# A deeper ring for the dense weights, chunk events in another order, expert weights in more homes, and z stores issued by ScalarE

### What is the reference?

```python
Qn, Kn, Vn = (_layernorm(a, ln1_g, ln1_b) for a in (Q, K, V))      # Q = layernorm(x); K, V = context, 154 rows
q, k, v = split_heads(Qn @ wq), split_heads(Kn @ wk), split_heads(Vn @ wv)   # 16 heads of 64
out = einsum(einsum(l2norm(q), l2norm(k)), v)
y = Q + out @ wo + bo
x = x + tanh(g_xattn) * (y + gelu(_layernorm(y, ln2_g, ln2_b) @ w1 + b1) @ w2 + b2)     # 512 -> 2048 -> 512
z = _layernorm(x)
Sm = swapaxes(softmax(z @ Wg.T), 1, 2)
G, I = top_k(Sm, 256)
out = G * (gelu(z[I] @ W1[e] + b1[e]) @ W2[e] + b2[e])             # 8 experts
x = x + tanh(g_ffn) * scatter_add(zeros, I, out)
```

### What was edited?

The ring of raw dense weights has four tiles instead of three, and dense pieces 8 to 15 use eight tiles of their own in the memory of the raw output weight (`wo_raw`), free once its products are done. One piece is split in each slot of phase 0, before the slot's events, instead of two in each odd slot. In the prologue the store of the second combined weight (WP1) is cut in three, and the norm and first split of chunk 1 are done earlier. In the dense phases `d` comes one slot earlier, the later `a` events have slots of their own, N and Q stand elsewhere, and the store of z is an event of ScalarE, one slot after the turn of z. In the expert phases each group of weights is split in two halves (up, down) with slots of their own, homes are named one by one (w: dense weights' place, r: ring, x, z, q: other memory), and the searches and lists move by some slots.

```diff
-DENSE_RING = 3
+DENSE_RING = 4
@@ FRONT
-... G3 w2 w3 w4 w5 r2 r3")
+... G3 n0 w2 w3 w4 w5 a0 r2 r3")
@@ conversions
+    def group(e, m, home, used, g, up, down=None):
+        order.append((e, m, home))
+        for half, slot in enumerate((up, up if down is None else down)):
+            at.setdefault((g + slot // SLOTS, slot % SLOTS), []).append((len(order) - 1, half))
...
+    group(0, 7, ("w", 7), (0, 4), g, 10, 13)
+    group(1, 4, ("x", 0), (1,), g, 15, 17)
+    group(1, 5, ("z", 0), (1,), g, 20, 21)
+    group(1, 6, ("q", 0), (1,), g, 32, 33)
...
+    homes = [("w", m) for m in range(GROUPS)] + [("r", k) for k in range(MW_RING)]
+    for n in range(GROUPS * (len(ITEMS) - HALVES)):
+        i, m = HALVES + n // GROUPS, n % GROUPS
+        group(ITEMS[i][0], m, homes[(n + 3) % len(homes)], (i,), DENSE + i - 1, 24 + 4 * m)
@@ phase_events
         for j in range(4):
             put((6, 12, 17, 23)[j], ("Z", g - 1, j))
             put((7, 13, 18, 24)[j], ("e", g - 1, j))
+            put((8, 14, 19, 25)[j], ("zs", g - 1, j))
             put(ROUTE[j], ("L", g - 1, j))
+    if g + 1 < DENSE:
+        put(5, ("a", g + 1, 1))
...
-            for off, name in ((0, "a"), (2, "B"), (2, "C"), (4, "d"), ((8, 7, 7, 8)[j], "F"), ((11, 10, 10, 11)[j], "g")):
+            for off, name in ((2, "B"), (2, "C"), ((4, 3, 3, 4)[j], "d"), ((8, 7, 7, 8)[j], "F"), ((11, 10, 10, 11)[j], "g")):
...
+    if g + 1 < DENSE:
+        put(11, ("a", g + 1, 2))
+        put(16, ("a", g + 1, 3))
@@ load_dense
-                if i < DENSE_RING:
-                    sp.wait_ge(kv_done, KV["t", i] + 1)
+                at = dense_at(i)
+                if at >= DENSE_RING:
+                    sp.wait_ge(pe_kv, KV["W", CT + at - DENSE_RING] + 1)
+                elif i >= DENSE_RING:
+                    sp.wait_ge(dn_lo, max(k for k in range(i) if dense_at(k) == at) + 1)
                 else:
-                    sp.wait_ge(dn_lo, i - DENSE_RING + 1)
-                sp.dma_start(dense_view(i), dense[i][0]).then_inc(s_dn[i % DENSE_RING], 16)
+                    sp.wait_ge(kv_done, KV["t", i] + 1 if i < 3 else KV["c", 2] + 1)
+                sp.dma_start(dense_view(i), dense[i][0]).then_inc(s_dn[at], 16)
@@ SyncE, ScalarE
-                            store_z(*i)
                             turn_z(*i)
...
+            def store_z(c, j):
+                act.wait_ge(z_lo, 4 * c + j + 1)
+                at = row0(c % HALF, j)
+                act.dma_start(z_rows[c // HALF][at:at + P, :], z_parts(c, j)).then_inc(s_zst[j % 2], 16)
@@ phase loop of ScalarE (of VectorE alike, with dense_lo)
+                    if g == 0 and p + 6 < len(dense):
+                        dense_hi(p + 6)
                     for e in PLAN[g][p]:
                         event(e)
-                    if g == 0 and p % 2 == 1:
-                        for i in (p + 5, p + 6):
-                            if i < len(dense):
-                                dense_hi(i)
```

More of the change, by code:

```diff
@@ L95, in prologue_schedule @@
             out.append((e[0], int(e[1:])))
-        elif e[0] in "ru":
+        elif e[0] in "rua":
             out.append((e[0], 1, int(e[1:])))
+        elif e[0] == "n":
+            out += [("N", 1, int(e[1:])), ("Q", 1, int(e[1:]))]
         else:
@@ L108, in conversions @@
 def conversions():
[L111 to L123, removed]
+    order, at, use = [], {}, {}
@@ L131, in conversions @@
[L131 to L138, removed]
+    g = DENSE - 1
+    for n, (e, m) in enumerate(((1, 0), (1, 1), (0, 0), (0, 1), (0, 2), (1, 2), (0, 3), (1, 3), (0, 4), (0, 5), (0, 6))):
+        group(e, m, ("r", m) if e else ("w", m), (1,) if e else (0, 4), g, (1, 3, 5, 8, 12, 14, 17, 19, 21, 25, 29)[n])
@@ new lines, in conversions @@
+    g = DENSE
+    group(0, 7, ("w", 7), (0, 4), g, 10, 13)
+    group(1, 4, ("x", 0), (1,), g, 15, 17)
+    group(1, 5, ("z", 0), (1,), g, 20, 21)
+    group(1, 6, ("q", 0), (1,), g, 32, 33)
+    g = DENSE + 1
+    group(1, 7, ("r", 0), (1,), g, 4, 8)
+    group(2, 0, ("r", 1), (2,), g, 10, 14)
+    group(2, 1, ("r", 2), (2,), g, 18, 20)
+    group(2, 2, ("r", 3), (2,), g, 24, 28)
+    group(2, 3, ("z", 0), (2, 3), g, 36)
+    g = DENSE + 2
+    group(2, 4, ("r", 0), (2, 3), g, 6, 8)
+    group(2, 5, ("r", 1), (2, 3), g, 12)
@@ new lines, in conversions @@
+    group(2, 6, ("r", 2), (2, 3), g, 18)
+    group(2, 7, ("r", 3), (2, 3), g, 21, 22)
+    g = DENSE + 3
+    for n in range(3):
+        group(2, n, ("r", n), (3,), g, (5, 10, 14)[n], (8, 12, 16)[n])
+    for m, home in enumerate((("r", 3), ("z", 0), ("r", 0), ("r", 1), ("r", 2), ("w", 0), ("w", 1), ("w", 2))):
+        group(1, m, home, (5,), g, (18, 22, 26, 33, 37, 41, 45, 49)[m], (20, 24, 28, 35, 39, 43, 47, 51)[m])
+    homes = [("w", m) for m in range(GROUPS)] + [("r", k) for k in range(MW_RING)]
@@ L139, in conversions @@
+    for n in range(GROUPS * (len(ITEMS) - HALVES)):
+        i, m = HALVES + n // GROUPS, n % GROUPS
+        group(ITEMS[i][0], m, homes[(n + 3) % len(homes)], (i,), DENSE + i - 1, 24 + 4 * m)
     return order, at, use
 def group_order(g):
-    return [4, 5, 6, 7, 0, 1, 2, 3] if g == DENSE + 3 else list(range(GROUPS))
+    return [4, 5, 6, 7, 3, 0, 1, 2] if g == DENSE + 3 else list(range(GROUPS))
 def phase_events(g):
@@ L197, in phase_events @@
     if g < DENSE - 1:
-        put(1, ("u", g + 1, 1))
+        put(7, ("u", g + 1, 1))
     if g == DENSE - 1:
@@ L211, in phase_events @@
         for j in range(4):
[L212 to L215, removed]
+            put((5, 6, 8, 10)[j], ("Z", 7, j))
+            put((6, 7, 9, 11)[j], ("h", 7, j))
+            put((7, 8, 10, 12)[j], ("e", 7, j))
+            put((8, 9, 11, 13)[j], ("zs", 7, j))
+            put((12, 14, 16, 18)[j], ("L", 7, j))
+        put(19, ("s1", 1), ("ex", 1), ("s2", 1), ("px", 1))
         for n in range(4):
-            put(20 + n, ("pt", 1, n))
+            put(23 + n, ("pt", 1, n))
     for k in range(STEPS):
-        for s, name in ((24 + 6 * k, "kc"), (28 + 6 * k, "k")):
+        for s, name in (((26, 34, 39, 44, 49, 54, 59, 66)[k], "kc"), ((30, 38, 43, 48, 53, 58, 63, 70)[k], "k")):
             if g == DENSE + s // SLOTS:
@@ L224, in phase_events @@
         put(0, ("gather", 2))
-        put(12, ("T", 2, 0))
-        put(14, ("T", 2, 1))
+        put(22, ("T", 2, 0))
+        put(24, ("T", 2, 1))
     if i == 2:
@@ L229, in phase_events @@
         put(8, ("tt", 1))
[L230 to L236, removed]
+        put(11, ("cp", 1))
+        lists(2, 1, 14)
+        put(20, ("gather", 3))
+        put(27, ("T", 3, 2))
+        put(28, ("T", 3, 3))
+        lists(0, 1, 24)
     if i == 3:
-        put(0, ("gather", 4), ("gather", 5))
+        lists(1, 1, 0)
+        put(0, ("gather", 4))
+        put(6, ("gather", 5))
         put(12, ("T", 4, 0))
@@ L262, in phase_events @@
     for p in range(SLOTS):
-        put(p, *[("v", n) for n in CONV_AT.get((g, p), [])])
+        put(p, *[("v", *n) for n in CONV_AT.get((g, p), [])])
     return at
@@ L350, in build @@
     PRE = [sum(len(turn_tiles(k)) for k in range(i)) for i in range(len(ITEMS) + 1)]
-    RING_END = {}
+    GROUP_END = {}
     for g in range(DENSE, PHASES):
         for s, m in enumerate(group_order(g)):
-            r = CONV[CONV_USE[g, m]][2]
-            if r is not None:
-                RING_END[r] = g * FT + 2 * s + 2
+            GROUP_END[CONV_USE[g, m]] = g * FT + 2 * s + 2
+    IN_HOME = {n: max((k for k in range(n) if CONV[k][2] == CONV[n][2]), default=None) for n in range(len(CONV))}
+    AT_HOME = {name: [n for n, (_, _, home) in enumerate(CONV) if home[0] == name] for name in "xq"}
     with ExitStack() as ctx:
@@ L421, in z_parts @@
         def z_parts(c, j):
+            if c == CHUNKS - 1 and j > 1:
+                return QREG[:, (j - 2) * D:(j - 1) * D].bitcast(F16)
             return (z[:, 1, :], xn[:, :])[two(c, j)].bitcast(F16)
@@ L470, in build @@
         count = sb("count", [P, 1])
+        draw = ctx_t + [PV[:, :]] + [wo_raw[:, c, :] for c in range(CT)]
         pos = b1raw[:, :, :].rearrange("p i n -> p (i n)")[:, 0:NT * E]
@@ L518, in build @@
         raw_lo = sem("raw_lo")
-        s_dn = [sem(f"dense_loaded{i}") for i in range(DENSE_RING)]
+        s_dn = [sem(f"dense_loaded{i}") for i in range(DENSE_RING + CT)]
         dn_hi = sem("dense_hi")
@@ L552, in build @@
         s_tT = [sem(f"token_turned{q}") for q in range(4)]
-        s_wst = sem("wp1_stored")
+        s_wst = [sem(f"wp1_stored{i}") for i in range(2)]
         s_wld = sem("wp1_loaded")
@@ L606, in build, with dense_at, dense_turn, quarters @@
             dense.append((t["L0_xattn_w2"][f * P:(f + 1) * P, :], [w2[i][:, f, :] for i in range(2)]))
+        FILL = 2 * DENSE_RING
+        TILES = (0, 1, 4, 5, 6, 7, 2, 3)
+        def dense_at(i):
+            return DENSE_RING + TILES[i - FILL] if 0 <= i - FILL < CT else i % DENSE_RING
+        def dense_turn(i):
+            return 16 * sum(dense_at(k) == dense_at(i) for k in range(i + 1))
```

(85 more changed lines are left out.)

63 lines of the change are left out of this document (26 added, 37 removed).

### Where does the old version spend its time?

The page is one execution under the profiler, slowest core; times in us unless marked ns, Lnnn a source line. Parts: engine busy times, 40 slices in busy tenths (PEclk is TensorE's granted clock), DMA queues, the critical chain, the costliest instruction groups (busy, mean ns, idle before and its releaser), DMA issues.

```text
span 1930.7 us, 25498 instructions
## 1 busy us (share of the span) xinstructions
PE 1795.1 (93%) x9460; PEld 875.0 (45%) x9460; DVE 1272.4 (66%) x2961; ACT 679.2 (35%) x1035; POOL 426.8 (22%) x319
## 2 busy tenths in 40 slices
PE   4877899999999999998999999889999999999997
PEld 2343333444444444444443444556666444444443
DVE  7777767776777768767787777578546454545342
ACT  3113333222222222232222245445545444444442
POOL 3222221322322323223222201011211211303021
PEclk9889999999999999999999999999999999999999
DMA  5202243322334332333222257446655555555451
GB/s 202 81 11 95 65 108 82 64 57 55 71 71 110 69 74 43 72 61 68 58 54 56 61 169 207 121 129 194 158 132 143 155 125 152 142 131 157 110 136 22
DMA packets 284504, 196.63 MB, mean 102 GB/s; under 512 B 191378, under 2 KB 238626, under 8 KB 284126
## 3 DMA queue, kind: packets, MB, share of 16 engines
q1 hardware_dynamic: 277214, 178.23, 34.9%
q0 software_dynamic: 7168, 16.78, 4.6%
HBM read 121.57 MB, written 27.26 MB: 77 GB/s over the span
## 4 chain that ended last, share of the span: by engine, by line
PE 61%; DVE 26%; DMA 5%; ACT 3%; issue 3%; POOL 1%; SPq 1%; POOLq 0%; ACTq 0%; DVEq 0%
PE ph L1711 24%; PE py L1746 24%; PE pa L1711 10%; DVE sb_hreg L1532 3%; DMA sb_qreg<-sb_wp 2%; DVE sb_wp L1299 2%; DVE sb_nwt L1159 2%; DVE sb_nwt L1157 2%; DVE sb_nwt L1188 1%; DVE sb_qreg L1197 1%; DVE sb_nwt L1161 1%; DMA sb_xT<-sb_wp 1%; DVE sb_qb_xh L1248 1%; ACT sb_hreg L1100 1%; PE py L1711 1%
## 5 line engine op out<-in xcount | busy, mean ns | idle before, releaser
L1532 DVE SCALAR_TENSOR_TENSOR sb_hreg<-sb_hreg 128x512 f16<-128x512 f32 (+1 forms) x304 | 218.4, 719 | 389.0 <-ACT sb_hreg L1100 388.4
L1711 PE MATMUL ph<-sb_arena,sb_w 128*128 128x512 f16 (+1 forms) x1920 | 403.5, 361 | 11.0 <-DVE sb_w L1172 9.3
L1746 PE MATMUL py<-sb_w,sb_hreg 128*128 128x512 f16 x1728 | 400.6, 381 | 7.6 <-DVE sb_hreg L1532 7.5
L1746 PE MATMUL py<-sb_wq_wp,sb_hreg 128*128 128x512 f16 x1320 | 309.0, 380 | 12.5 <-DVE sb_hreg L1532 12.5
L1711 PE MATMUL ph<-sb_arena,sb_wq_wp 128*128 128x512 f16 (+1 forms) x1728 | 315.6, 334 | 0.0
L1711 PEld LDWEIGHTS ph<-sb_arena,sb_w 128*128 128x128 f16 x1920 | 187.2, 98 | 202.9 <-issue 13.4
L1746 PEld LDWEIGHTS py<-sb_w,sb_hreg 128*128 128x128 f16 x1728 | 166.8, 98 | 205.0 <-DVE sb_hreg L1532 12.1
L1095 ACT ACTIVATE sb_hreg<-ph,sb_b1m 128x256 f32<-128x256 f32 (+1 forms) x176 | 100.1, 569 | 375.3 <-PE ph L1711 375.3
L1711 PEld LDWEIGHTS ph<-sb_arena,sb_wq_wp 128*128 128x128 f16 x1728 | 169.7, 98 | 135.3 <-issue 0.8
L1711 PE MATMUL pa<-sb_wq_wp,sb_xT 128*128 128x512 f16 x768 | 181.0, 394 | 19.9 <-DMA sb_xT<-sb_wp 12.9
L1746 PEld LDWEIGHTS py<-sb_wq_wp,sb_hreg 128*128 128x128 f16 x1320 | 127.1, 98 | 159.1 <-DVE sb_hreg L1532 18.0
(11 more groups left out here) (234 smaller groups left out, 1783.7 us busy)
## 6 DMA issues: line engine op xcount, KB each, us to landing
sb_wp<-in_L_ffn_W_dram SPq DMA_DIRECT2D x152, 512.0 KB, 4.4
sb_xin<-in_x_dram SPq DMA_DIRECT2D x32, 256.0 KB, 2.8
out_dram<-sb_arena SPq DMA_DIRECT2D x32, 256.0 KB, 2.2
z_scratch<-sb_z SPq DMA_DIRECT2D x30, 256.0 KB, 2.3
sb_z<-in_L_xattn_w_dram SPq DMA_DIRECT2D x22, 256.0 KB, 3.2
sb_rows<-in_L_ffn_b_dram SPq DMA_DIRECT2D x11, 256.0 KB, 5.1
sb_zT<-in_L_xattn_w_dram SPq DMA_DIRECT2D x10, 256.0 KB, 3.4
sb_arena<-in_L_xattn_wk_dram SPq DMA_DIRECT2D x4, 512.0 KB, 8.0
```

The lines of the kernel that those rows point to most:

```text
L1532: STT(hT[:, i, 1, 0:N], gf[:, i, 0:N], HS, hT[:, i, 0, 0:N], ALU.mult, ALU.subtract).then_inc(h_split, 1)
L1711: x = mm(out, lhs(a, k), rhs(b, k), start=(k == 0 and i == 0), stop=(k == n - 1 and i == 2))
L1746: x = mm(py[:, q, :], hT[:, s % 2, a, j * P:(j + 1) * P], w_of(b), start=(s == 0 and i == 0), stop=(s == FT - 1 and i == 2))
```

### How long did it take before?

| | |
|---|---|
| median of the runs | 1923.58 us |
| profiled execution, its own time | 1933.89 us |
| its span | 1930.7 us |
| TensorE busy | 1795.1 us (93%) |
| VectorE busy | 1272.4 us (66%) |
| ScalarE busy | 679.2 us (35%) |
| GpSimd busy | 426.8 us (22%) |
| granted TensorE clock, mean | 0.981 |

### Did it help?

The changed kernel takes 1867.22 us, median of four runs (1866.54 to 1869.41), against 1923.29 us of the kernel before (also four runs): a ratio of 0.97 with a 95% interval of 0.9684 to 0.9715.

The account below looks back on a forecast made before the run. TensorE, busy for 93% of the span, was taken as the bound, so only idle time and slow matmuls after pauses could be won. 11 + 7 + 5 - 3 = 20 us off 1923.6 gave 1904 us, range 1884 to 1924.

Parts of the forecast that it names:

- four waits of TensorE that were named: TensorE idle: dense-weight split 9.3 us (first chunk's feed-forward), turned q 14.9, turned x 12.9, split hidden tile 20.0.
- The turns: Attention products' waits for turned q and x: 7 of 27.8 us back, by ScalarE's stores and q's split one slot earlier.
- The store of z on ScalarE: Storing from ScalarE frees SyncE's in-order queue of a wait for the split sum; part of the turns' 7 us.
- a cost of 3 us: ScalarE issues 32 stores, each after a VectorE wait; slots before the first chunk gain the next chunk's first split: 3 us.
- The route by which the kernel could have become slower: ScalarE, stopped at 32 stores for 1 us each, holds up gelu: about 1936 us; slower by over 0.2%: 0.12.
- The late dense weights: First chunk's feed-forward: some 14 us hang on late dense weights; four ring tiles and wo's memory take 11 back.
- The slow matmuls: First chunk's feed-forward: 12 matmuls take 4.21 us instead of 2.75 after a pause; three pauses cost about 4.4 us.
- The experts: Down products' waits for the split hidden tile: halved conversions over more homes and slots take 5 of 20.0 us back.

### Why was the prediction right in its direction and wrong in its size?

The forecast was 20 us faster; 56.1 us were measured. The direction was right, and of the four waits of TensorE that were named, those for the turned q, the turned x and the late dense weights all but went; the fourth, for the split hidden tile, fell by only 1.3 us in total. Every gain in the sum was too small, and two of the reasons were wrong. The step that failed worst is the one for the turns, the DMAs that transpose x and q for the attention: it put the new places of x's split, of the norms and of the statistics at nothing. TensorE's largest wait in total, 20.6 us for GpSimd in the prologue, was missing from the forecast's list of its main idle times; it is 20.6 us in both kernels and changes nothing in the sum.

**The main cause is the new order of events in the dense phases**, the slots in which x and q are split and turned and the norms and statistics are made. With the old order put back and all else of the change kept, the kernel took 1923.33 us, a ratio of 0.9983 to the kernel before: nothing of the gain was left. 12.3 us of that loss come from ScalarE's stores of z, which do harm only in the old order; with these back on SyncE as well the kernel took 1911.06 us, 41.6 us more than the 1869.47 us with the stores alone put back. So the order itself is worth about 42 us. That is the largest single part, but the parts overlap: what the order, the ring and the expert slots each cost when put back adds up to more than the whole gain.

**The turns: 7 us of 27.8 were forecast.** The step behind it was that the split chain on VectorE "stays as long", so that only the store's departure from SyncE's queue and one slot for q could help. The length of the chain was not what mattered; its place moved: the split of the second tile of x starts 26.0 us into a phase instead of 33.3, as it stands ahead of the chain of small instructions for y's deviations. The waits for the turned q and x fell from 27.8 to 1.5 us, and dense phases 1 to 6 from 794.2 to 764.8 us. Putting back x's split and norms alone cost 16.3 us, putting back q's one slot alone about 15 (runs from 1872.51 to 1888.36 us); the whole old order costs more than their sum, and how the two combine was not tried.

**The store of z on ScalarE: part of the 7 us as a gain through SyncE's queue, and part of a cost of 3 us.** Neither is there. With the store back on SyncE the kernel took 1869.47 us instead of 1867.22, and dense phases 1 to 6 differed by 0.2 us. The route by which the kernel could have become slower, ScalarE stopped at each store for 1 us, did not come about either. What did harm, in the old order alone, was a store issued 0.6 us behind a turn of x: six such turns landed 4.3 to 5.4 us after their issue instead of 3.1. The other part of the 3 us, the first split of chunk 1 in the slots before the first chunk, may be there: TensorE waits 3.93 us before its first down products instead of 2.38, and these 12 matmuls take 5.30 us instead of 4.45, 2.4 us together. In the runs with the new prologue that wait lies between 2.23 and 4.45 us, and whether the split causes it was not tried.

**The late dense weights: 11 us were forecast, 20.4 came in the first stage.** With the ring of three put back the stage up to the end of the first dense phase took 328.5 us instead of 305.4, but with the old order put back and the deep ring kept 320.1. So each of the two is needed there, and the effects overlap. The forecast knew of VectorE's wait of 23.9 us but priced only TensorE's own wait of 9.3 us with its slow matmuls. With the ring of three VectorE stood 39.1 us before late pieces, and hidden splits, attention sums and x's splits waited behind them. What the split of one piece in each slot and the moved events of the prologue bring by themselves stays open.

**The slow matmuls** were counted for three pauses in the first dense phase and nowhere else. Of the 65.0 us between the two profiles 23.6 are TensorE's busy time for the same 9460 matmuls, 7.6 of them in dense phases 1 to 6 and 6.2 in the first six expert phases. With q's split one slot later, one pause of 3.64 us was followed by 24 matmuls in 7.98 us instead of 5.34, at a granted clock of 0.66.

**The experts: 5 us were forecast for the halves and the homes; 14.7 came, mainly for another reason.** The waits for the split hidden tile did fall there, from 14.6 to 8.0 us, but the halves and homes are not what brought the time: with the old homes and whole conversions put back the first six expert phases lost 1.7 us, no more than they vary by themselves, and with the old slots of the last z chain, the search, the lists and the gathers 13.3 us (1881.91 us in all). In these phases 4.4 us of waits of the last chunk's logits for the turned z came back, the waits for the split hidden tile grew by 4.3 us, and TensorE's busy time for the same matmuls by 5.5; smaller waits fell. The forecast had not looked at these slots.

**Not every part is shown to help.** With the pair statistics, those of the third and fourth tile, back in slot 1 the kernel took 1865.80 us, 1.4 us less, which is within the spread from one set of runs to another; phases 1 to 4 were 1.3 us shorter each and phase 5 was 1.2 us longer.

### What carries over to other kernels?

Where engines work through fixed lists in order, ask of every wait what stands ahead of its producer in the list: putting x's split behind a chain of small instructions again, with the norms in their old slots, cost 16.3 us here without any work being added. Price a wait of TensorE with the matmuls behind it, as a range, and the wait of an in-order engine with all that stands behind it in the queue, whichever name the profile then gives to the loss. Parts of one change overlap: the sum of the losses when they are undone one by one can be far more, or less, than the gain, so undo them in pairs where the single losses do not add up.

### What did the runs show of the hardware that was not expected?

With 256 KB stores that ScalarE issued 0.6 us behind a transposing DMA of SyncE, six such transposes landed 4.3 to 5.4 us after their issue, against 3.1 us when SyncE issued the same stores 1.3 us behind them; over the kernel the difference was 12.3 us. The next transpose also followed closer in the first case (1.29 to 1.33 us against 1.91 to 1.97), so how much of the delay is the store's alone is not shown. The Trainium skill, page "DMA: Bandwidth & Descriptors", section "Issuing engines are not separate DMA queues", says that DMAs from either engine run on the same 16 DMA engines and interleave, and that issuing from several engines saves only the time of the issue. The traces fit both: the transposes were later by 1.2 to 2.3 us with the other engine's store beside them, and in the new order the two issuers differ by 0.2 us in phases 1 to 6.

Pauses of equal length went either way. In the kernel before, the same 24 matmuls in two neighbouring phases:

```profile
408.21 7.03 PE L1711 MATMUL pa<-sb_wq_wp,sb_qreg 128*128 128x512 f16 x24 [1.99 <-DMA sb_qreg<-sb_wp]
...
539.61 5.34 PE L1711 MATMUL pa<-sb_wq_wp,sb_qreg 128*128 128x512 f16 x24 [1.99 <-DMA sb_qreg<-sb_wp]
```

The mean granted clock was 0.76 in the first stretch and 1.00 in the second. With the old order put back, a pause of 3.27 us was even followed by 24 matmuls in 5.34 us. What a pause of such a length costs can therefore differ between neighbouring phases of one run.
